# Attention scores as two tiles of 64 and 48 sources, with the values' norm and the output product in small parts

### What is the reference?

```python
x = x + L0_conv(_gn(x))            # two deformable convolutions
x = x + L1_conv(_gn(x))            # below

q, k, v = Wq x, Wk x, Wv x         # 8 images x 8 heads, 32 channels, 28 x 28 pixels
q, k = sigmoid(q), sigmoid(k)
v = v / max(norm(v, axis=1), 1e-12)
Ik, Ikv = integral(k), integral(einsum('bfhw,bghw->bfghw', k, v))
for w in (1, 2, 4):                # box sides 28, 14, 7
    wk, wkv = box(Ik, 28 // w), box(Ikv, 28 // w)
    attn = einsum('bdhw,bdfhw->bfhw', q, wkv)
    norm = einsum('bdhw,bdhw->bhw', q, wk)
    outs.append(attn / (norm[:, None] + 1e-06))
y = Wout @ concatenate(outs) + bout
```

### Which lines change?

A score product becomes two, for the sources 0 to 63 and 64 to 111, each with its own weights and its own partitions of the bank; the mask products too. Where two boxes do not fit in one bank, the cut lies between them instead of in the middle of the rows. The squares and lengths of the values' norm go by blocks of 112 pixels, and the division by pairs of heads. The output product goes in 8 parts of 196 pixels instead of 4 of 392. The places of the inserted products move, and the loop over images 1 to 6 is unrolled on all engines.

```diff
-        RING, SLOTS, MOST_ROWS = 5, 4, 512 // S
+        RING, SLOTS = 5, 4
+        SIDES = ((0, 64), (64, BP))
...
-        def pieces(n):
-
-            parts = -(-n // MOST_ROWS)
-            cuts = [n * i // parts * S for i in range(parts + 1)]
-            return list(zip(cuts, cuts[1:]))
+        def pieces(n, m):
+
+            return [(0, n + m)] if n + m <= 512 else [(0, n), (n, n + m)]
...
-        Y_AT = [17, 19, 21, 23]
-        QK_AT = list(range(36, 44))
-        V_AT = list(range(44, 44 + NB))
+        Y_AT = list(range(15, 23))
+        QK_AT = list(range(32, 40))
+        V_AT = list(range(40, 40 + NB))
...
+        PLACES = -(-USED // RING) * RING
+        QUARTER = PIX // 4
...
-        OUT0_AT, OUT1_AT = 35, 8
+        OUT0_AT, OUT1_AT = 35, 7
...
-        RES_AT, XN_AT, VN_AT, V3_AT = 28, 34, 51, 3
+        RES_AT, XN_AT, VN_AT, V3_AT = 26, 30, V_AT[-1] + 3, 3
...
-            def lengths(b):
-
-                dve.wait_ge(k.s_vf, since(NB * (b + 1)))
-                for a, z, t in sq:
-                    dve.tensor_tensor(t[:, 0:(z - a) * C], flat[:, a * C:z * C], flat[:, a * C:z * C],
-                                      ALU.mult).then_inc(k.s_sq, 1)
...
+            def squares(b, t):
+                dve.wait_ge(k.s_vf, since(NB * b + t + 1))
+                dve.tensor_tensor(sq[:, t % 4], vf[:, t, :], vf[:, t, :], ALU.mult).then_inc(k.s_sq, 1)
+
+            def length(b, t):
+
+                dve.wait_ge(k.s_sq, since(NB * b + t + 1))
+                dve.tensor_reduce(norm[:, 0, t * HEADS:(t + 1) * HEADS],
+                                  sq[:, t % 4].rearrange("p (h d) -> p h d", d=HD), AX.X, ALU.add
+                                  ).then_inc(k.s_n2, 1)
...
-                dve.tensor_tensor(by_head, by_head, norm[:, 1, :].unsqueeze(2)
-                                  .broadcast_to([BP, NB * HEADS, HD]), ALU.mult).then_inc(k.s_vn, 1)
+                for e in range(2 * p, 2 * p + 2):
+                    one = norm[:, 1, :].rearrange("p (t h) -> p t h", h=HEADS)[:, :, e:e + 1]
+                    at = vf[:, :, e * HD:(e + 1) * HD]
+                    dve.tensor_tensor(at, at, one.broadcast_to([BP, NB, HD]), ALU.mult).then_inc(k.s_vn, 1)
...
-            with dve.Fori(1, B - 1) as b:
+            for b in range(1, B - 1):
                 image(b, False, False)
...
-                        mm = pe.matmul(bank[:, lo - a:hi - a], stacks[:, 0, head, t * BP:(t + 1) * BP],
-                                       stacks[:, 1 + w, head, of:of + hi - lo], start=first, stop=True,
-                                       skip_group_check=True)
+                        for c, d in SIDES:
+                            mm = pe.matmul(bank[c:d, lo - a:hi - a], stacks[:, 0, head, t * BP + c:t * BP + d],
+                                           stacks[:, 1 + w, head, of:of + hi - lo], start=first, stop=True,
+                                           skip_group_check=True)
...
-                            mm = pe.matmul(bank[:, lo - a:hi - a], rowa[:], rowb[:, side, of:of + hi - lo],
-                                           start=False, stop=True, skip_group_check=True)
+                            for c, d in SIDES:
+                                mm = pe.matmul(bank[c:d, lo - a:hi - a], rowa[:, c:d],
+                                               rowb[:, side, of:of + hi - lo], start=False, stop=True,
+                                               skip_group_check=True)
...
-                    mm = three_passes(pe, ring[:, bank, 0:HALF],
+                    mm = three_passes(pe, ring[:, bank, 0:QUARTER],
                                       lambda a: wo[:, a, kt, mt * 128:(mt + 1) * 128],
-                                      lambda a: ot[:, kt, a, h * HALF:(h + 1) * HALF], kt == 0, kt == KT - 1)
+                                      lambda a: ot[:, kt, a, c * QUARTER:(c + 1) * QUARTER], kt == 0,
+                                      kt == KT - 1)
...
-            with pe.Fori(1, B - 1) as b:
+            for b in range(1, B - 1):
                 image(b, False, False)
```

More of the change, by code:

```diff
@@ L1544, in at_slot @@
             return (0, width(0, u), 2 * HALF)[w]
-        def pieces(n):
-            parts = -(-n // MOST_ROWS)
-            cuts = [n * i // parts * S for i in range(parts + 1)]
-            return list(zip(cuts, cuts[1:]))
-        in_unit = [pieces((width(0, u) + width(1, u)) // S) for u in range(NU)]
+        def pieces(n, m):
+            return [(0, n + m)] if n + m <= 512 else [(0, n), (n, n + m)]
+        in_unit = [pieces(width(0, u), width(1, u)) for u in range(NU)]
         first_chunk = [2 * sum(map(len, in_unit[:u])) for u in range(NU + 1)]
@@ L1562, in stage_attention @@
         NCH = chunk_at(NU)
-        Y_AT = [17, 19, 21, 23]
-        QK_AT = list(range(36, 44))
-        V_AT = list(range(44, 44 + NB))
+        Y_AT = list(range(15, 23))
+        QK_AT = list(range(32, 40))
+        V_AT = list(range(40, 40 + NB))
         others = sorted(Y_AT + QK_AT + V_AT)
-        NQK, NY, PLACES = len(QK_AT), len(Y_AT), NCH + len(others)
-        assert PLACES % RING == 0
+        NQK, NY, USED = len(QK_AT), len(Y_AT), NCH + len(others)
+        PLACES = -(-USED // RING) * RING
+        QUARTER = PIX // 4
         def place(n):
@@ L1648, in stage_attention @@
         ot = sb("ot", [128, KT, 2, PIX], F16)
-        sq = [(a, min(a + 4, NB), t[0:BP].rearrange("p k q -> p (k q)")) for a, t in ((0, xn), (4, qf))]
+        sq = xn[0:BP].rearrange("p k q -> p (k q)")[:, 0:4 * C].rearrange("p (s c) -> p s c", c=C)
         w32 = ot[:].rearrange("p k a q -> p (k a q)").bitcast(F32)
@@ L1764, in _ @@
             image(0, True, False)
-            with sp.Fori(1, B - 1) as b:
+            for b in range(1, B - 1):
                 image(b, False, False)
@@ L1816, in _ @@
             image(0, True)
-            with pool.Fori(1, B) as b:
+            for b in range(1, B):
                 image(b, False)
@@ L1871, in qk_low, with one_over_length @@
                                          ALU.mult, ALU.subtract).then_inc(k.s_qlo, 1)
-            flat = vf[:].rearrange("p t c -> p (t c)")
-            by_head = flat.rearrange("p (h d) -> p h d", d=HD)
-            def lengths(b):
-                dve.wait_ge(k.s_vf, since(NB * (b + 1)))
-                for a, z, t in sq:
-                    dve.tensor_tensor(t[:, 0:(z - a) * C], flat[:, a * C:z * C], flat[:, a * C:z * C],
-                                      ALU.mult).then_inc(k.s_sq, 1)
[L1882 to L1888, removed]
+            def squares(b, t):
[6 more added lines that the diff above has]
+                                  ).then_inc(k.s_n2, 1)
+            def one_over_length(b):
                 dve.wait_ge(k.s_n1, since(b + 1))
@@ L1893, in norm_v, with v_norm @@
                 dve.reciprocal(norm[:, 1, :], norm[:, 1, :]).then_inc(k.s_rn, 1)
+            def v_norm(b, p):
                 dve.wait_ge(k.s_rn, since(2 * b + 2))
-                dve.tensor_tensor(by_head, by_head, norm[:, 1, :].unsqueeze(2)
-                                  .broadcast_to([BP, NB * HEADS, HD]), ALU.mult).then_inc(k.s_vn, 1)
+                for e in range(2 * p, 2 * p + 2):
+                    one = norm[:, 1, :].rearrange("p (t h) -> p t h", h=HEADS)[:, :, e:e + 1]
+                    at = vf[:, :, e * HD:(e + 1) * HD]
+                    dve.tensor_tensor(at, at, one.broadcast_to([BP, NB, HD]), ALU.mult).then_inc(k.s_vn, 1)
             def v_low(b, p):
@@ L1925, in y_sum @@
             def y_sum(b, j, bank):
-                mt, a = j // 2, j % 2 * HALF
+                mt, a = j // 4, j % 4 * QUARTER
                 dve.wait_ge(k.s_res, since(b + 1))
                 dve.wait_ge(k.s_y, since(NY * b + j + 1))
-                dve.scalar_tensor_tensor(xb[:, 1, mt, a:a + HALF], ring[:, bank, 0:HALF], so[:, 0:1],
-                                         xb[:, 1, mt, a:a + HALF], ALU.mult, ALU.add).then_inc(k.s_ysum, 1)
+                dve.scalar_tensor_tensor(xb[:, 1, mt, a:a + QUARTER], ring[:, bank, 0:QUARTER], so[:, 0:1],
+                                         xb[:, 1, mt, a:a + QUARTER], ALU.mult, ALU.add).then_inc(k.s_ysum, 1)
             def image(b, first, last):
@@ L1954, in image @@
                         qk_low(b + 1, QK_AT.index(u - 1))
-                    if u == VN_AT:
-                        lengths(b + 1)
+                    if u - 1 in V_AT:
+                        squares(b + 1, V_AT.index(u - 1))
+                    if u - 2 in V_AT:
+                        length(b + 1, V_AT.index(u - 2))
                     if u == VN_AT + 1:
-                        norm_v(b + 1)
-                    if u - VN_AT - 2 in range(PAIRS - 1):
-                        v_low(b + 1, u - VN_AT - 2)
+                        one_over_length(b + 1)
+                    if u - VN_AT - 2 in range(PAIRS):
+                        v_norm(b + 1, u - VN_AT - 2)
+                    if u - VN_AT - 4 in range(PAIRS - 1):
```

(44 more changed lines are left out.)

### What did one profiled run look like?

One profiled execution on the slowest core, in us unless ns is written; L12 is line 12 of the kernel. 1 busy time (PEld: TensorE's weight loads), 2 busy tenths in 40 slices (PEclk: granted clock), 3 DMA queues, 4 the chain that ended last, 5 costly groups with the idle time before them and its releaser, 6 DMA issues. The chain is left out here.

```text
span 5010.9 us, 105867 instructions
## 1 busy us (share of the span) xinstructions
PE 4530.9 (90%) x42616; PEld 3382.1 (67%) x42616; DVE 2637.4 (53%) x4107; ACT 2249.6 (45%) x4153; POOL 642.7 (13%) x756
## 2 busy tenths in 40 slices
PE   4499999999999767899999999999969988899887
PEld 2298898998998734566666666666746555555554
DVE  5644444444444267444444444344437767776674
ACT  4534334334334167333333333333327656666564
POOL 0000000000000000000000000000005445454454
PEclk9799999999999988899999999999979988998898
DMA  4322312312312152412212213122122232322331
GB/s 166 90 57 74 90 56 74 91 55 74 91 55 74 40 181 94 106 55 64 86 59 82 65 54 95 50 86 62 55 68 80 75 91 80 95 74 67 93 83 49
DMA packets 166275, 392.98 MB, mean 78 GB/s; under 512 B 39334, under 2 KB 108438, under 8 KB 161612
## 3 DMA queue, kind: packets, MB, share of 16 engines
q1 hardware_dynamic: 165804, 386.44, 25.8%
HBM read 300.32 MB, written 66.18 MB: 73 GB/s over the span
## 5 line engine op out<-in xcount | busy, mean ns | idle before, releaser
L140 PE MATMUL m_ps_y<-weights,m_hh 128*112 128x512 f16 (+1 forms) x6720 | 1356.3, 358 | 21.3 <-DVE m_hh L1404 21.3
L140 PE MATMUL l_ps_h<-l_xo,weights 128*128 128x224 f16 (+1 forms) x13824 | 1196.5, 246 | 0.6 <-ACT l_h L964 0.6
L140 PEld LDWEIGHTS l_ps_h<-l_xo,weights 128*128 128x128 f16 x13824 | 1162.9, 96 | 34.5 <-issue 0.9
L140 PEld LDWEIGHTS m_ps_y<-weights,m_hh 128*112 128x112 f16 x6720 | 838.9, 130 | 454.2 <-DVE m_hh L1404 24.4
L1908 DVE SCALAR_TENSOR_TENSOR a_sm<-a_ring,a_sm 112x392 f16<-112x392 f32 (+9 forms) x1408 | 626.8, 492 | 253.3 <-ACT a_sm L2052 250.6
L2052 ACT ACTIVATE a_sm<-a_ring 112x392 f16<-112x392 f32 (+9 forms) x1408 | 558.2, 451 | 320.7 <-PE a_ring L2168 211.2
L1795 POOL TENSOR_TENSOR a_sm<-a_sm,a_mask 112x392 f16<-112x392 f16 (+4 forms) x640 | 524.2, 831 | 630.7 <-DVE a_sm L1908 573.3
L2189 PE MATMUL a_acc<-a_sm,a_v 112*64 112x392 f16 (+7 forms) x6720 | 540.6, 293 | 33.8 <-ACT a_raw L2035 23.0
L1427 DVE TENSOR_TENSOR m_y<-m_ps_y,m_y 112x512 f16<-112x512 f32 x280 | 177.7, 637 | 714.1 <-ACT m_y L1381 714.1
L1381 ACT ACTIVATE m_y<-m_ps_y 112x512 f16<-112x512 f32 x280 | 154.3, 551 | 826.5 <-PE m_ps_y L140 826.5
L2156 PE MATMUL a_ring<-a_stacks 128*112 128x336 f16 (+11 forms) x1984 | 430.1, 303 | 80.5 <-DVE a_sm L1908 53.9
(11 more groups left out here) (177 smaller groups left out, 4017.6 us busy)
## 6 DMA issues: line engine op xcount, KB each, us to landing
l_cm<-pos_d SPq DMA_DIRECT2D x56, 882.0 KB, 6.5
m_cm<-pos_d SPq DMA_DIRECT2D x56, 882.0 KB, 5.8
a_stacks<-q_d SPq DMA_DIRECT2D x288, 98.0 KB, 2.2
h_d<-l_h SPq DMA_DIRECT2D x56, 448.0 KB, 3.2
o_h<-h_d SPq DMA_DIRECT2D x56, 448.0 KB, 3.3
m_h<-h_d SPq DMA_DIRECT2D x56, 448.0 KB, 4.0
l_row<-pos_d SPq DMA_DIRECT2D x56, 441.0 KB, 8.2
m_row<-pos_d SPq DMA_DIRECT2D x56, 441.0 KB, 6.7
```

The costliest lines, as they stand in the source:

```text
L140: mm = pe.matmul(out, lhs(a), rhs(b), start=start and i == 0, stop=stop and i == 2, skip_group_check=True)
```

### How long did it take before?

| | before |
|---|---|
| median of 3 runs (lowest to highest) | 5011.43 us (5005.9 to 5011.64) |
| the profiled execution: its time, its span | 5012.68 us, 5010.9 us |
| TensorE busy, its weight loads | 4530.9 us (90%), 3382.1 us (67%) |
| VectorE, ScalarE, GpSimd busy | 2637.4 us (53%), 2249.6 us (45%), 642.7 us (13%) |
| mean granted TensorE clock | 0.95 |

### What was predicted before the run?

TensorE was taken as the limit for most of an image; 9 us from waits and clock plus 8 from scores, less 2 for output, made 15 us per image, 105 over seven: 4905 us, range 4825 to 4985.

### What happened to the run time?

New time over old: 0.9917, so faster.

| | before | after |
|---|---|---|
| median (lowest to highest) | 5010.09 us (5005.9 to 5011.64, 4 runs) | 4965.27 us (4964.13 to 4974.33, 4 runs) |
| profiled execution, its span | 5012.68 us, 5010.9 us | 4964.13 us, 4962.2 us |
| one image to the next | 153.3 us | 146.6 us |
| TensorE busy, idle per image | 136.9 us, 16.4 us | 121.9 us, 24.6 us |
| VectorE busy per image | 112.8 us | 113.9 us |

The ratio is 0.9917 (95% interval 0.9905 to 0.993): 45 us faster, where 105 us were forecast. The lower three rows are sevenths of the seven image periods between the first and the last start of the values' inverse norm. In the profile after, the row of that instruction gives the period, (4774.6 - 3748.6) / 7; it answers to the first row.

The account below looks back on a forecast made before the run.

Parts of the forecast that it names:

- TensorE for the limit in most of an image: Attention, images 153 us apart: TensorE limits most of an image, 85 to 100% busy in three stretches out of four.
- 9 of the 15 us lost around the values' norm and the loop's end: Per image, 8.4 us idle and about 7 us from lower clock; small parts and the unrolled loop win back 9 us.
- the 7 us that the forecast put down to the lower clock: Around the values' norm, granted clock falling to 0.76, 0.50 and 0.71 costs about 7 us more per image.
- The scores: 8 us per image: Attention's score and mask products: 18 ns less for each of 400, some 50 products dropped (about 5 us); 8 us after overlap.
- That the sides stream together: Score and mask products: if both sides stream together as the sums do, 18 ns less for each of 400.
- The way to slower, 5180 us: Sides run one after the other; scores' streams repeat, some 30 us per image, kernel about 5180 us; chance of slower 0.12.
- That nothing is won where queries and keys are made: Where queries and keys are made, VectorE is full and keeps its work, so no gain there.
- 109 of 146 us: VectorE's work per image in the attention, which the forecast said it keeps.
- The output in quarters, 2 us more: Output product in quarters takes 72 more loads, costing about 2 us per image.

### Why the prediction came out too large

The forecast was 105 us: 15 us per image over seven images. The kernel became 45 us faster, 5010.1 to 4965.3 us.

**The main cause.** One part, the split of the scores, gives the whole of the measured gain by itself: put into the old kernel alone it gave 4965.8 us. It takes 15.3 us per image from TensorE's busy time, but only 5.6 of them from the period; the other 9.7 turn into idle time, because in much of an image something else sets the pace. The forecast had taken TensorE for the limit in most of an image because it was 85 to 100% busy there; the busy share did not show that. All other parts of the change together were worth half a microsecond beside the split (4965.8 against 4965.3 us), and 11 us without it (the changed kernel with the split undone took 4998.8 us). They saved time at one end of the image and lost it at the other.

**The step that failed: 9 of the 15 us lost around the values' norm and the loop's end counted as won per image.** There the saving came, and larger: of the 56 units of an image, the stretch from unit 46 to unit 4 of the next image fell from 43.7 to 33.1 us, and TensorE's waits for issue at the loop's end (14.1 us over seven images) are gone. But the next stretch, units 4 to 18, grew from 34.9 to 41.9 us, all of it TensorE's idle time (2.4 to 9.3 us). The granted clock moved along: in one image of either trace it rose from 0.77 to 0.95 in the first of these stretches and fell from 0.90 to 0.80 in the second, and over seven images its mean is 0.92 in both kernels. So the 7 us that the forecast put down to the lower clock were moved, not won.

The change also moved the start of the output product from unit 17 to unit 15, and that product hangs on a chain that a shorter TensorE did not shorten: inverse norm, two transfers through memory, six divisions on GpSimd between its masks, two copies (the inverse is that of the attention's sums, made once per pair of heads). From the inverse to the product it took 24.6 to 26.4 us in the changed kernel, and 24.5 to 25.4 with the split undone, where TensorE had 14.7 us more work per image. In the kernel before, the last copy ended 23.4 to 24.5 us behind the inverse, and 23.1 to 23.5 with the split alone; but there TensorE came to the product only at unit 17 and never waited for it. In the changed kernel it waits 3.0 us for the copies in each image, and the work of units 15 and 16 and a larger part of the output product (90 of 144 instructions instead of 29 of 72) come behind the chain and not beside it. With the output product back at its old units and in its old four parts, and nothing else undone, that stretch took 34.4 us again and the kernel 4943.3 us, 22 us less.

The transfers at the border hold it up as well: with the norms sent ahead of nine of the stack loads, and the keys' store ahead of a spreading, the kernel took 4939.2 us, and most of that gain lies in the stretch from unit 46 (33.1 to 29.5 us). Over seven images ScalarE waited 30.2 us for the transfer of the sums and VectorE 16.3 us for that of their norms, which neither did before. These waits do not make the stretch behind unit 4 long: with the output product put back they stayed and that stretch was 34.4 us, and with the transfers reordered they were gone and it was 40.8 us. ScalarE's row (us in total, times, longest) in the changed kernel:

```profile
ACT a_raw L2042 <- DMA a_num<-a_raw: 30.2, 6, 5.5
```

With the output put back:

```profile
ACT a_raw L2042 <- DMA a_num<-a_raw: 31.2, 6, 5.8
```

The prediction read the waits that the change removes, and not what had been hidden under them.

**The scores: 8 us per image.** What arrived was near it (5.6 us with the split alone), but that is partly luck: TensorE lost 15.3 us of busy time, about twice what was forecast, and most of it did not arrive. The reason was another too. The forecast took it from cheaper weight loads, 94 against 112 ns; a pair of the new loads costs 108 ns. What fell is the price of the turns between scores and sums. The same unit's stretch of work at full clock took 2.25 us before and 1.72 with both in 64 columns, and the median turn from a mask to a sum 133 and 33 ns. An image before has 157 turns between scores or masks and sums; at 0.1 us each they are worth some 16 us, an estimate from these medians, and 15.3 us of busy time went. The Trainium skill (TensorEngine Tiling (Array Packing), Key Properties) says that "Changing tiling mode (not just tile) drains the TensorE"; the trace fits that, with some 0.1 us saved at each turn, but shows only the cost and not what happens in the engine.

**That the sides stream together** was right: four score products of 308 and 112 columns in two halves take 0.35 us, the two undivided ones took 0.39. The way to slower, 5180 us, did not come.

**That nothing is won where queries and keys are made** was right: 41.9 us before, 41.5 after, with VectorE busy for about 38 of them in either. The same stretch took 42.7 us with the split alone, although TensorE had less to do. The forecast's "109 of 146 us" for VectorE does not follow from its own sum, which leaves 138 us for an image; measured, it is busy for 112.8 of 153.3 us before and 113.9 of 146.6 after.

**The output in quarters, 2 us more** came out near for the loads and left out the place: in one image of either trace the output product keeps TensorE busy for 13.0 us before and 14.9 after, partly at a lower clock. What its earlier place costs was put at nothing.

What stays open: of the 7.5 us that the stretch behind unit 4 won back with the output in its old place, 5.4 reappeared in the stretch after it. Most of that, 4.4 us, is work of TensorE that moved there; why no other time of that stretch absorbed it was not tested. Nor was it tested whether the place of the output product or the size of its parts costs the 22 us, or whether these 22 us and the 26 us of the reordered transfers add up.

### What carries over to other kernels?

When a change removes a wait, ask what work was running beside it unseen: a chain of transfers and small operations that takes 25 us needs 25 us of units in front of its reader, and a faster engine gives it more units to cover, not fewer. Look for changes of tile shape in an alternating sequence of products; making both shapes alike can pay although it doubles the instructions. An order of transfers fits one schedule: the same two moves took 26 us from the changed kernel and added 23 us to the one before.

### What did the runs show of the hardware that was not expected?

Turning between products of 112 columns and products of 64 cost about 0.1 us each time, on top of the columns that stream (0.48 against 0.36 us behind six products of 280 columns; from a mask to a sum, medians of 133 ns in the kernel before and 33 ns with the split alone). The waits of the weight loads point the same way. In the changed kernel, seven images, they are:

```profile
PEld a_acc L2203 <- issue: 25.7, 69, 1.3
...
PEld a_ring L2168 <- issue: 5.6, 23, 1.1
```

With the split undone, which is the only difference:

```profile
PEld a_acc L2203 <- issue: 49.4, 193, 1.5
...
PEld a_ring L2168 <- issue: 29.8, 126, 1.1
```

Waits for nothing but issue fell from 319 to 92, and from 79.2 to 31.3 us. A pair of loads of 64 and 48 columns was hardly cheaper than one load of 112: 108 against 112 ns.
